# Masked attention on one core: the reciprocal's last factor through a PSUM bank, the normalising product split between GpSimd and VectorE

## The diff under test

The step `newton` is gone. The step `norm` now takes one bank of the ring. ScalarE writes `2 - l * r` into that bank, in the block in which the product is made, instead of into `sums` two or more blocks earlier. GpSimd, where it made `r * (2 - l * r)`, now multiplies `raw` by `r` in place (`weigh`). VectorE multiplies the bank by `raw` into `ot`. In blocks 0 and 4 of a phase `norm` moves ahead of the attention step.

```diff
-    after = {0: {0: [("norm", 0)], 4: [("norm", 1)], 6: [("st", 0)]},
-             1: {0: [("norm", 0)], 1: [("st", 1), ("st", 2)], 2: [("agg", 0)], 3: [("st", 3)], 4: [("norm", 1), ("agg", 1)]}}[pp]
+    after = {0: {6: [("st", 0)]}, 1: {1: [("st", 1), ("st", 2)], 2: [("agg", 0)], 3: [("st", 3)], 4: [("agg", 1)]}}[pp]
...
-            order += [("max", (n, 0)), ("s", (n, 0)), ("s", (n, 1)), ("max", (n, 1))] + attention
+            order += [("max", (n, 0)), ("s", (n, 0)), ("s", (n, 1)), ("max", (n, 1))]
+            if n % 4 == 0:
+                order.append(("norm", n // 4))
+            order += attention
...
-        if n % 4 == 2:
-            order.append(("newton", 0 if n > 4 else 1))
...
-BANKS_OF = {"s": 2, "max": 2, "prj": 1, "mt": 1, "v": 1, "o": 1, "l": 1}
+BANKS_OF = {"s": 2, "max": 2, "prj": 1, "mt": 1, "v": 1, "o": 1, "l": 1, "norm": 1, "norm_own": 1}
...
+            if kind == "norm":
+                return S["n_done"], n_half(s - 1, idx)
...
-            def normalise(s, f):
-
-                fs = slice(f * HALF, (f + 1) * HALF)
-                dve.wait_ge(S["ot_out"], n_half(s, f))
+            def normalise(s, f, bank):
+
                 if s >= 2:
                     dve.wait_ge(S["o_full"], n_four(s // 2 - 1, 2 * f + 1))
-                dve.wait_ge(S["newton"], n_half(s, f) * 3)
-                nc.vector.tensor_tensor(out=ot[:, s % 2, fs], in0=raw[:, f], in1=rsum[:, fs], op=ALU.mult).then_inc(S["n_done"], 1)
+                dve.wait_ge(S["weighed"], n_half(s, f))
+                dve.wait_ge(S["newton"], n_half(s, f) * 2)
+                nc.vector.tensor_tensor(out=ot[:, s % 2, f * HALF:(f + 1) * HALF], in0=bank[:], in1=raw[:, f], op=ALU.mult).then_inc(S["n_done"], 1)
...
-            def complement(count, queries):
-
-                act.wait_ge(S["newton"], count * 3 - 2)
-                nc.scalar.activation(sums[:, queries], sums[:, queries], ACT.Identity, bias=two[:, 0:1], scale=-1.0).then_inc(S["newton"], 1)
+            def complement(count, queries, place):
+
+                act.wait_ge(S["newton"], count * 2 - 1)
+                nc.scalar.activation(place, sums[:, queries], ACT.Identity, bias=two[:, 0:1], scale=-1.0).then_inc(S["newton"], 1)
...
-                        elif kind == "newton":
-                            f = idx
-                            complement(n_half(s - f, f), slice(f * HALF, (f + 1) * HALF))
+                        elif kind in ("norm", "norm_own"):
+                            act.wait_ge(*bank_free(*taken[0][1]))
+                            complement(n_half(s - 1 if kind == "norm" else s, idx), slice(idx * HALF, (idx + 1) * HALF), banks[0][:])
...
+            def weigh(s, f):
+
+                pool.wait_ge(S["ot_out"], n_half(s, f))
+                nc.gpsimd.tensor_tensor(out=raw[:, f], in0=raw[:, f], in1=rsum[:, f * HALF:(f + 1) * HALF], op=ALU.mult).then_inc(S["weighed"], 1)
...
                         if n % 4 == 2 and s - f >= 0:
-                            exact(n_half(s - f, f), queries)
+                            weigh(s - f, f)
```

More of the change, by code:

```diff
@@ L49, in phase_order @@
         extra = {0: [("o", 3)], 2: [("dev", 0), ("dev", 1)], 4: [("scale", 0), ("scale", 2)], 5: [("scale", 4), ("scale", 6)]}
-        after = {0: [("norm", 0)], 1: [("st", 1), ("st", 2)], 2: [("st", 3), ("agg", 0), ("agg", 1)], 4: [("norm", 1)]}
+        after = {1: [("st", 1), ("st", 2)], 2: [("st", 3), ("agg", 0), ("agg", 1)]}
     blocks = []
@@ L55, in phase_order @@
         if last and pp == 1 and n == 7:
-            order += [("s", (n, 0)), ("s", (n, 1))] + attention
+            order += [("s", (n, 0)), ("s", (n, 1)), ("norm_own", 0)] + attention
         elif n % 4 == 3:
@@ L203, in masked_attention_residual_norm @@
                  "ident_set const_set sel_set st_full pv_done ot_out max_full mt_full prj_full prj_out v_full l_full o_full "
-                 "masked max_red m_done mrow_done lo_done n_done half_done l_copied r_near newton y_sum y_stat y_aggr "
+                 "masked max_red m_done mrow_done lo_done n_done half_done l_copied r_near newton weighed y_sum y_stat y_aggr "
                  "pair_done xh_done xl_done wh_done wl_done y_rstd y_tail tail_done y_done p_ready hi_done v_ready conv near_done sum_done xb_done")
@@ L260, in bank_free @@
                 return S["l_copied"], n_half(s - idx, idx)
+            if kind == "norm":
+                return S["n_done"], n_half(s - 1, idx)
+            if kind == "norm_own":
+                return S["n_done"], n_half(s, idx)
             return S["y_sum"], n_four(b - 1, idx)
@@ L271, in present @@
                 return not (last and pp == 1)
-            if kind in ("att_before", "norm") or kind in ("l", "newton", "raw") and idx == 1:
+            if kind in ("att_before", "norm") or kind in ("l", "raw") and idx == 1:
                 return not (first and pp == 0)
@@ L514, in body @@
                             continue
+                        if kind in ("norm", "norm_own"):
+                            ring.take(kind, idx, b, pp)
+                            continue
                         if kind == "o":
@@ L697, in body @@
                             mask(s, *idx, banks)
-                            if last and pp == 1 and idx == (7, 1):
-                                normalise(s, 0)
-                                sum_pair()
                         elif kind == "max":
@@ L705, in body @@
                         elif kind == "norm":
-                            normalise(s - 1, idx)
+                            normalise(s - 1, idx, banks[0])
+                        elif kind == "norm_own":
+                            normalise(s, idx, banks[0])
+                            sum_pair()
                         elif kind == "o":
@@ L746, in _ @@
             residual(B - 1, 1, out_banks[1])
-            dve.wait_ge(S["newton"], 4 * B * 3)
+            dve.wait_ge(S["weighed"], 4 * B)
             nc.vector.tensor_tensor(out=ot[:, 1, quarters[1]], in0=ot_ps[:, HALF // 2:HALF], in1=rsum[:, quarters[1]],
@@ L873, in body @@
                             continue
-                        banks = [bank for bank, _ in ring.take(kind, idx, b, pp)] if kind in BANKS_OF else []
+                        taken = ring.take(kind, idx, b, pp) if kind in BANKS_OF else []
+                        banks = [bank for bank, _ in taken]
                         if kind == "split_w":
@@ L924, in _ @@
             near_reciprocal(n_half(2 * B - 1, 1), quarter)
-            complement(4 * B, quarter)
+            complement(4 * B, quarter, sums[:, quarter])
             deviation(B - 1, slice(0, 4), 2 * B - 1)
@@ L948, in ratio @@
                 nc.gpsimd.tensor_tensor(out=l, in0=l, in1=r, op=ALU.mult).then_inc(S["newton"], 1)
+            def weigh(s, f):
+                pool.wait_ge(S["ot_out"], n_half(s, f))
+                nc.gpsimd.tensor_tensor(out=raw[:, f], in0=raw[:, f], in1=rsum[:, f * HALF:(f + 1) * HALF], op=ALU.mult).then_inc(S["weighed"], 1)
             def exact(count, queries):
                 l, r = sums[:, queries], rsum[:, queries]
-                pool.wait_ge(S["newton"], count * 3 - 1)
-                nc.gpsimd.tensor_tensor(out=r, in0=r, in1=l, op=ALU.mult).then_inc(S["newton"], 1)
+                pool.wait_ge(S["newton"], count * 2)
+                nc.gpsimd.tensor_tensor(out=r, in0=r, in1=l, op=ALU.mult).then_inc(S["weighed"], 1)
             def low_tokens(b, f):
```

## The program it belongs to

```python
# x (8, 1024, 256) float32, adj (8, 1024, 1024) bool, four heads of 64
q, k, v = heads(x @ Wq), heads(x @ Wk), heads(x @ Wv)
sim  = einsum('bhid,bhjd->bhij', q, k) * 64 ** -0.5
sim  = where(adj, sim, -max)
attn = softmax(sim)
out  = einsum('bhij,bhjd->bhid', attn, v)        # heads side by side again
y    = layernorm(x + out @ Wo + bo)
```

## Baseline

| | before |
|---|---|
| time, median of three | 861.45 us |
| time of the profiled execution | 861.22 us |
| its span | 859.4 us |
| TensorE matmul busy | 832.0 us, 97% |
| VectorE busy | 780.8 us, 91% |
| GpSimd busy | 790.2 us, 92% |
| ScalarE busy | 582.0 us, 68% |
| chain of work that ended last | TensorE 80%, VectorE 15%, issue 2% |
| of it the normalising product, line 650 | 3% |
| mean granted clock of TensorE | 0.995 |

### Its profile

One profiled execution on the slowest core, in us unless ns is written; L12 is line 12 of the kernel. 1 busy time (PEld: TensorE's weight loads), 2 busy tenths in 40 slices (PEclk: granted clock), 3 DMA queues, 4 the chain that ended last, 5 costly groups with the idle time before them and its releaser, 6 DMA issues.

```text
span 859.4 us, 15248 instructions
## 1 busy us (share of the span) xinstructions
PE 832.0 (97%) x5134; PEld 461.5 (54%) x5134; DVE 780.8 (91%) x1845; ACT 582.0 (68%) x975; POOL 790.2 (92%) x497
## 2 busy tenths in 40 slices
PE   9999999999999999999999999999999999999986
PEld 4545555545555555555655555555565555555443
DVE  5899998999999989899899998899988999989967
ACT  5677666568765687657776677676786667764473
POOL 3699999999999999999999999999999999998694
PEclk9999999999999999999999999999999999999998
DMA  6121120000500004000140013201031000400022
GB/s 202 37 75 38 50 86 26 13 26 13 172 26 14 26 30 155 26 13 26 47 138 27 14 37 93 80 26 37 14 114 59 13 1 14 135 2 1 1 74 73
DMA packets 40555, 44.09 MB, mean 51 GB/s; under 512 B 1952, under 2 KB 36384, under 8 KB 40480
## 3 DMA queue, kind: packets, MB, share of 16 engines
q1 hardware_dynamic: 39936, 42.87, 15.6%
q10 hardware_dynamic: 544, 0.26, 0.1%
HBM read 34.73 MB, written 8.39 MB: 50 GB/s over the span
## 4 chain that ended last, share of the span: by engine, by line
PE 80%; DVE 15%; issue 2%; ACT 1%; DMA 1%; POOL 0%; SPq 0%; DVEq 0%; ACTq 0%
PE ot_ps L413 24%; PE ps L395 17%; PE ps L430 9%; PE ps L460 8%; PE ps L498 6%; DVE ps L623 6%; PE ps L401 5%; PE ps L472 5%; DVE ps L608 4%; PE ps L490 3%; DVE ot L650 3%; PE ps L436 1%; PE ps L445 1%; PE ps L482 1%; DVE mx L623 1%
## 5 line engine op out<-in xcount | busy, mean ns | idle before, releaser
L988 POOL TENSOR_TENSOR psums<-psums,probs 128x1024 f32<-128x1024 f32 x188 | 449.9, 2393 | 20.2 <-ACT probs L778 8.6
L778 ACT ACTIVATE probs<-ps 128x512 f32<-128x512 f32 x512 | 290.7, 598 | 216.0 <-DVE ps L608 212.8
L623 DVE CUSTOM_DVE_ANT_0 ps<-ps,mask_n 128x512 f32<-128x512 f32 x512 | 340.9, 712 | 47.1 <-PE ps L430 45.5
L608 DVE SCALAR_TENSOR_TENSOR ps<-mask_t,ps 128x512 f32<-128x512 uint8 x512 | 321.0, 693 | 12.7 <-PE ps L401 12.7
L413 PE MATMUL ot_ps<-probs,v_sb 128*64 128x512 f32 x1024 | 247.9, 605 | 0.0
L395 PE MATMUL ps<-staged 64*128 64x512 f32 x1536 | 225.4, 398 | 3.0 <-ACT probs L778 3.0
L395 PEld LDWEIGHTS ps<-staged 64*128 64x128 f32 x1536 | 142.9, 185 | 57.3 <-DVE mx L623 23.5
L413 PEld LDWEIGHTS ot_ps<-probs,v_sb 128*64 128x64 f32 x1024 | 62.2, 136 | 117.5 <-issue 115.8
L430 PE MATMUL ps<-staged 64*128 64x512 f32 x512 | 111.3, 450 | 14.1 <-DVE mx L623 13.2
L401 PE MATMUL ps<-mrow,sel 64*128 64x512 f32 x512 | 102.7, 394 | 0.1
L973 POOL TENSOR_TENSOR staged<-plain,staged 128x512 fp32r<-128x512 f32 x64 | 87.6, 1370 | 9.7 <-ACT plain L824 9.7
(11 more groups left out here) (94 smaller groups left out, 810.7 us busy)
## 6 DMA issues: line engine op xcount, KB each, us to landing
adj_u<-in_adj_dram SPq DMA_DIRECT2D x32, 256.0 KB, 4.4
mask_t<-in_adjt_dram SPq DMA_DIRECT2D x32, 256.0 KB, 4.4
y<-in_x_dram SPq DMA_DIRECT2D x16, 512.0 KB, 3.9
xt_sb<-in_xt_dram SPq DMA_DIRECT2D x15, 512.0 KB, 3.6
out_dram<-y SPq DMA_DIRECT2D x14, 512.0 KB, 2.9
out_dram<-y SPq DMA_DIRECT2D x4, 256.0 KB, 2.3
xt_sb<-in_xt_dram SPq DMA_DIRECT2D x2, 256.0 KB, 3.4
wv<-in_wv_dram SPq DMA_DIRECT2D x1, 256.0 KB, 6.1
```

Of the source, the lines that this page charges most:

```text
L608: nc.vector.scalar_tensor_tensor(out=banks[h][:], in0=mask_t[:, j, f * HALF:(f + 1) * HALF], scalar=-1.0, in1=banks[h][:], op0=ALU.add, op ...
L623: nc.vector.tensor_tensor_reduce(out=banks[h][:], in0=banks[h][:], in1=mask_n[:, i, a * HALF:(a + 1) * HALF], scale=1.0, scalar=-3.0e38, o ...
L778: nc.scalar.activation(probs[n % RING][:, h, a], banks[h][:], ACT.Exp, scale=SCALE * BIG).then_inc(S["p_ready"], 1)
L988: nc.gpsimd.tensor_tensor(out=psums[:, :, f], in0=psums[:, :, f], in1=both[:, :, a], op=ALU.add).then_inc(S["sum_done"], 1)
```

## Measured

New time over old: 0.9824, so faster.

| | before | after |
|---|---|---|
| time, median | 861.4 us (6 runs, 860.98 to 862.43) | 846.43 us (6 runs, 845.99 to 846.91) |
| ratio | | 0.9824, 95% interval 0.9814 to 0.9835 |
| span of the profiled execution | 859.4 us | 844.3 us |
| TensorE busy, and the rest of the span | 832.0 us, 27.4 us | 828.6 us, 15.7 us |
| VectorE busy | 780.8 us | 749.5 us |

The kernel became 15.0 us faster. These are VectorE's groups after; they answer to the earlier trace rows.

A forecast was written before the change was run, and what follows sets the result against it. The prediction took TensorE to bound the kernel, busy 832.0 of 859.4 us. From 861.45 us it took 11 us (13.2 us of waits less about 2 us for new ones), giving 850.5 us, 8 in 10 between 845.5 and 858.

The forecast's parts named there:

- TensorE bounds the kernel, and VectorE holds it up where a normalising product falls: Whole span: TensorE busy 832.0 of 859.4 us; VectorE, 91% busy, delays it at normalising products, 13.2 us in 16 waits.
- The long products are those that run while GpSimd works: VectorE's normalising product: 2.80 us at 434.57 with GpSimd adding, against 0.68 us at 409.64, where it did not.
- With one operand in PSUM the product takes some 0.7 us: VectorE's 31 normalising products: some 0.7 us each, 31 x 1.19 = 37 us less on VectorE, mostly in TensorE's shade.
- The complement is ready 0.6 us after VectorE is free: Long product's place: bank ready at 435.2, VectorE free since 434.6; product ends near 435.9, not 437.4; 0.87 us wait goes.
- A short one ends about 0.5 us later, without harm: Normalising products that were already short: each ends about 0.5 us later, harmless where VectorE had slack.
- The ring's slot shortens TensorE's lead by a bank: Ring of PSUM banks: the product's bank cuts TensorE's lead by one bank, and one score bank waits for the product.
- On the path: Gain in kernel time: 13.2 us of TensorE's waits less about 2 us for new waits, counted as 11 us.
- first term: TensorE's waits for the bank of VectorE's maxima: 13.2 us in 16 places, counted as gain.
- second term: New waits brought by the change: about 2 us, taken off the gain.
- The strongest way to a slower kernel: Product waits for late ScalarE at nearly all 31 places, TensorE behind it, 0.5 us each; near 866 us; slower 0.08.

## Afterwards

### Why the prediction was right on direction and range, and short on size

The main cause: before, the normalising product on VectorE read two SBUF tiles and stood still until the instruction that GpSimd was running had ended, up to 2.9 us for 0.69 us of work. VectorE then came late to its maxima, and TensorE, which bounds the kernel, waited for their PSUM bank. With the operand's place exchanged and nothing else (a bank reserved in both kernels, old places of the reciprocal's steps in both) the time fell from 867.06 to 845.10 us; the second of the two reads whatever lies in the bank and so leaves out the division by the row sums, but its product is of the same size; with the changed kernel's operand put back into SBUF it rose from 846.43 to 866.23 us. Either way the operand is worth some 20 to 22 us where a bank is reserved. With the product of the changed kernel made three times over, so that VectorE is held again while GpSimd is not, the kernel took 883.34 us: it is VectorE's lateness that costs.

The gain comes from three steps, by kernels that differ by one step each: reserving the bank, with the long product, +5.5 us (861.57 to 867.06); the PSUM operand -22.0 us (to 845.10); complement and weighing, both moved, +1.3 us (to 846.43). They add up to 15.1 us. The last step is small and across two sessions, so it is the least certain of the three.

Point by point:

- *TensorE bounds the kernel, and VectorE holds it up where a product falls.* Right. Over the same work in the middle of the kernel TensorE was idle 10.6 of 624.6 us before and for none of 612.3 us after. Of its 16 listed waits for the maxima, 15 stood behind one of the 16 products of 2.5 us or more; the seven of 1.10 to 1.81 us brought none.
- *The long products are those that run while GpSimd works, the short ones those where it does not.* Not so as it stands. At the short product at 409.64 us GpSimd was not adding, but it was working, on an instruction of 128x4 elements that had begun 0.18 us earlier, and it was GpSimd that waited, 0.95 us in place of 0.23. What decides is what GpSimd has begun when the product is issued, and how long that still runs: the long product at 434.57 us ended 0.55 us after GpSimd's addition. The prediction took the short length from another sum with a PSUM operand and gave no reason for it; its size was right, and the reason came from the traces.
- *With one operand in PSUM the product takes some 0.7 us, 37 us less on VectorE.* Right: 692 ns each, 58.0 to 21.4 us, so 36.6 us. Most of it lay in TensorE's shade, as said: the kernel gained 15.0.
- *The complement is ready 0.6 us after VectorE is free, and the long product's end comes 1.5 us earlier.* Right: at the product at 430.14 us VectorE waited 0.63 us, and the product's end came 1.32 us after VectorE was free, instead of 2.80 at the same place of a batch before. The complement itself took 700 ns in the mean. At 16 of the 31 products it was ready in time and VectorE has no listed wait.
- *A short one ends about 0.5 us later, without harm.* Right: VectorE waited 0.42 or 0.43 us at the products that had been short in the middle, and no wait of TensorE stands behind them.
- *The ring's slot shortens TensorE's lead by a bank, and a score bank waits for the product.* True of the order. Reserved alone, with the long product still there, the slot cost 5.5 us. After, no wait of TensorE for the product is listed.
- *On the path: 13.2 us of listed waits, less about 2 us for new ones, so 11 us.* This is the step that missed, by 4 us, though the time stayed in the range. Its first term was too small: with the bank reserved and the operand read from it, and nothing else moved, the kernel gained 861.57 - 845.10 = 16.5 us. The list of waits has only the time in which TensorE had no matmul running; in the change its busy time fell too, 832.0 to 828.6 us, for the same 5134 matmuls. The middle of the kernel shows it: the same work took 624.6 us before, with 10.6 us idle, and 612.3 us after, so 1.7 us of the 12.3 came off busy time. Why the busy time shrinks with the waits is not shown; the ends of matmuls in it are modelled. The second term was too large: the late complement and the weighing cost some 1.3 us together, although VectorE waits 9.7 us for ScalarE.
- *The strongest way to a slower kernel: ScalarE late at nearly every product, near 866 us.* The wait came, 9.7 us in 15 places, but on VectorE alone; TensorE has no listed wait for the product. The price was summed wrongly too: 31 times 0.5 us on top of the old waits is 861.45 + 15.5 = 877 us; 866 comes out only from 850.5, where the old waits are gone.

What stays open: how the 1.3 us are split between the late complement and the weighing, what the slot costs, beyond listed waits, when the product is short, and why TensorE's busy time fell. None of these was tried alone.

### What to carry to other kernels

When one line's mean is far above its minimum, look at the spread and at what the other engines ran at those moments; if the long ones all end a fixed time after another engine's instruction, their length is a wait and not work. For an elementwise VectorE instruction beside a busy GpSimd, one operand in PSUM did that here, for the price of one bank and 1.3 us of moved steps. What a shorter instruction on another engine is worth goes by the engine that bounds the stretch, and not by its own saving: of 36.6 us taken off VectorE, 15.0 us reached the end. The idle time of the bounding engine gives the size, but is no bound: in the middle TensorE had idled 10.6 us, and 12.3 were gained. Nor does a TensorE without idle time prove that nothing is left, as the kernel with the PSUM operand and the reciprocal's steps in their old places, which leaves out the division, passed the same stretch in 610.6 us in place of 612.3.

### What the runs showed of the hardware that was not expected

- The end of a blocked product is set by GpSimd and not by its own start. In the kernel before, a product begun at 226.70 us, 0.16 us into GpSimd's addition, took 2.80 us. With the changed kernel's operand put back into SBUF the same product waited for ScalarE, began at 229.91 us, 1.45 us into the addition, and took 1.51 us. Both ended 0.55 us after the addition. The mean fell from 1871 to 1502 ns in that way, yet VectorE waited 10.2 us for ScalarE on top, TensorE waited 14.0 us in 16 places for the product, and the kernel took 866.23 us. A shorter mean for such an instruction is no gain by itself.
- The blocking goes both ways and hits small instructions too: a GpSimd instruction on 128x4 elements took 0.95 us beside the product and 0.23 us elsewhere, and GpSimd's first addition of a half took 2478 ns in the mean before and 2387 ns after.
- Reserving a PSUM bank that nobody writes cost 5.5 us where its holder was late. Here the price hung on the step that frees the bank: with that step short, TensorE had no listed wait for it.
